# Routing weights spread by DMA for the later expert pairs of a Macaron transformer block, with a shorter run-down of the first layer

**Trace summary.** One profiled execution on the slowest core, in us unless ns is written; L12 is line 12 of the kernel. 1 busy time (PEld: TensorE's weight loads), 2 busy tenths in 40 slices (PEclk: granted clock), 3 DMA queues, 4 the chain that ended last, 5 costly groups with the idle time before them and its releaser, 6 DMA issues.

```text
span 379.2 us, 6513 instructions; the slowest of 8 cores (375.7 to 379.2 us)
## 1 busy us (share of the span) xinstructions
PE 356.4 (94%) x2129; PEld 220.4 (58%) x2129; DVE 263.2 (69%) x786; ACT 205.6 (54%) x515; POOL 167.0 (44%) x135
## 2 busy tenths in 40 slices
PE   5998999999979899999999999999789999999996
PEld 3564555677655555545554555644445677776763
DVE  0595589648766877857887877879863456877465
ACT  3381222456545776647775786646792454445443
POOL 0307600455763445564555255453600456546651
PEclk9999999999998999999999999999989999999999
DMA  7930380400000111000111221311210000000000
GB/s 180 293 119 2 157 230 2 144 23 0 2 1 0 31 29 30 30 30 1 30 57 57 56 57 57 82 32 58 91 50 29 0 1 1 2 1 28 3 0 28
DMA packets 8577, 19.19 MB, mean 51 GB/s; under 512 B 1792, under 2 KB 2688, under 8 KB 8160
## 3 DMA queue, kind: packets, MB, share of 16 engines
q1 hardware_dynamic: 7824, 18.58, 16.6%
q10 hardware_dynamic: 720, 0.20, 0.2%
HBM read 15.04 MB, written 3.74 MB: 50 GB/s over the span
## 4 chain that ended last, share of the span: by engine, by line
PE 53%; DVE 10%; ACT 7%; issue 3%; POOL 2%; DVEq 0%; POOLq 0%
PE misc_ps L815 8%; PE weights_or_transposed L793 4%; PE up_or_scores L767 4%; ACT stage L1049 4%; PE misc_ps L828 4%; PE gate_or_scores L767 3%; PE out_or_transposed L514 2%; PE out_or_transposed L516 2%; PE out_or_transposed L515 2%; PE up_or_scores L514 2%; PE weights_or_transposed L654 2%; PE qk_ps L514 2%; PE up_or_scores L516 2%; PE up_or_scores L515 2%; PE gate_or_scores L514 2%
## 5 line engine op out<-in xcount | busy, mean ns | idle before, releaser
L1138 POOL TENSOR_TENSOR hidden_lo<-hidden,hidden_hi 128x512 fp32r<-128x512 f32 x44 | 57.2, 1300 | 89.1 <-ACT hidden_hi L997 87.0
L991 ACT ACTIVATE hidden<-gate_or_scores 128x512 f32<-128x512 f32 x60 | 35.9, 598 | 77.7 <-PE gate_or_scores L516 69.2
L1439 DVE TENSOR_TENSOR hidden<-hidden,up_or_scores 128x512 f32<-128x512 f32 x60 | 41.0, 685 | 38.4 <-PE up_or_scores L516 31.4
L1203 POOL TENSOR_TENSOR swapped<-swapped,rot_k 128x512 f32<-128x512 f32 x16 | 20.4, 1278 | 49.6 <-DVE swapped L1486 49.6
L1059 ACT COPY e_cols<-weights_or_transposed 128x512 f32<-128x512 f32 (+1 forms) x48 | 25.0, 521 | 27.7 <-PE out_or_transposed L793 27.7
L1418 DVE TENSOR_TENSOR hidden<-hidden,weights_or_transposed 128x512 f32<-128x512 f32 x53 | 36.1, 682 | 5.5 <-PE weights_or_transposed L654 5.5
L815 PE MATMUL misc_ps<-e_cols,v 128*64 128x512 f32 (+3 forms) x256 | 39.1, 448 | 0.0
L1497 DVE CUSTOM_DVE_ANT_0 up_or_scores<-up_or_scores,causal 128x256 f32<-128x256 f32 (+2 forms) x64 | 30.2, 524 | 7.1 <-PE up_or_scores L767 7.0
L1497 DVE CUSTOM_DVE_ANT_0 gate_or_scores<-gate_or_scores,causal 128x256 f32<-128x256 f32 (+2 forms) x64 | 30.2, 524 | 7.0 <-PE gate_or_scores L767 7.0
L997 ACT CAST hidden_hi<-hidden 128x512 fp32r<-128x512 f32 x51 | 31.1, 614 | 4.9 <-DVE hidden L1418 2.8
L1203 POOL TENSOR_TENSOR swapped<-swapped,rot_q 128x512 f32<-128x512 f32 x16 | 20.4, 1275 | 29.6 <-DVE swapped L1486 25.4
(11 more groups left out here) (226 smaller groups left out, 871.2 us busy)
## 6 DMA issues: line engine op xcount, KB each, us to landing
inv_bc<-inv_scratch SPq DMA_DIRECT2D x32, 128.0 KB, 3.0
w_split_scratch<-w SPq DMA_DIRECT2D x3, 1024.0 KB, 7.8
w<-w_split_scratch SPq DMA_DIRECT2D x12, 256.0 KB, 3.3
stage<-in_w_ffn SPq DMA_DIRECT2D x2, 768.0 KB, 13.8
stage<-in_w_attn SPq DMA_DIRECT2D x3, 512.0 KB, 7.0
stage<-in_w_ffn SPq DMA_DIRECT2D x2, 576.0 KB, 9.5
x<-in_x SPq DMA_DIRECT2D x2, 256.0 KB, 6.4
rot_q<-in_rot_q SPq DMA_DIRECT2D x1, 512.0 KB, 14.9
```

Of the source, the lines that this page charges most:

```text
L991: nc.scalar.activation(hidden_at(k)[:], gate_ps[k % 2][:], ACT.Silu).then_inc(silu_done, 1)
L1138: tt(lo[:], hidden_at(k)[:], hi[:].bitcast(F32), ALU.subtract).then_inc(lo_up, 1)
L1203: tt(swapped[kind][:], swapped[kind][:], rot[kind][:, T:], ALU.mult).then_inc(sin_up, 1)
L1439: nc.vector.tensor_mul(h[:], h[:], up_bank(k)[:]).then_inc(up_used, 1)
```

**Timings so far.**

| | us |
|---|---|
| median of 3 runs (381.19 to 382.72) | 382.32 |
| the profiled execution | 380.97 |
| its span, slowest of 8 cores (375.7 to 379.2) | 379.2 |
| PE busy | 356.4 (94%) |
| DVE busy | 263.2 (69%) |
| ACT busy | 205.6 (54%) |
| POOL busy | 167.0 (44%) |

**Computes.**

```
x = x + 0.5 * ffn(layernorm(x))
x = x + attention(layernorm(x))      # 16 heads of 64, rotary, causal, softmax
x = x + 0.5 * ffn(layernorm(x))      # the same weights as the first
ffn(x) = shared(x) + sum over the 8 chosen of 32 experts of weight[t, e] * expert_e(x)
expert(x) = down(silu(gate(x)) * up(x))   # 64 hidden units; the shared one has 128
weight = sigmoid scores of the chosen 8 (from the best 2 of 4 groups), over their sum, times 2.5
```

**Change tried.** For pairs from p = 9, 5, 3 and 6 on in turns 0 to 3 (`SPREAD_FROM`) the selector matmul goes. PE transposes the fp32 weights once a turn, ACT copies them to `left`, SP writes them to DRAM as rows (4 DMAs a turn) and reads each pair's two rows back, each broadcast over 64 partitions (2 DMAs of 128 KB a pair), into one of 12 tiles. Eight tiles lie in the attention's `v`, four are new. Such a pair is weighed one step after its step. DVE's product with silu goes into the up bank in place, and the weighing reads that bank and writes `hidden`, or, where the low part is DVE's, the bank again. The next up_mm on a bank waits for the weighing, or for the low part there. There are two up banks after step 8, as before. ACT's high cast and the low part move to the step of the weighing, down_mm to j + 3. The run-down of the first layer ends at step 36 instead of 38, with values and scores moved up. The attention weights are cast in six pieces of 512 columns in another order, four of the low parts on POOL. Some small steps of the norm move by one or two steps. The diff, cut:

```diff
...
+SPREAD_FROM = (9, 5, 3, 6)
+V_TILES = 2 * KB
+OWN_TILES = 4
+W_TILES = V_TILES + OWN_TILES
+V_FIRST = (0, 2, 4, 6, 1, 3, 5, 7, 8, 9, 10, 11)
+OWN_FIRST = (8, 9, 10, 11, 0, 1, 2, 3, 4, 5, 6, 7)
+TILE_ORDER = (V_FIRST, V_FIRST, OWN_FIRST, OWN_FIRST)
...
 START_AT = (28, 30, 32, 34)
-VALUES_AT = (30, 32, 35, 37)
-SCORES_AT = {35: 0, 36: 1, 38: 2}
+VALUES_AT = (30, 32, 34, 36)
+SCORES_AT = {34: 0, 35: 1, 36: 2}
+LOW_ON_DVE = (27, 29, 31, 33, 65, 66, 67)
+PIECES_ON_POOL = (2, 3, 4, 5)
+PIECES_LOW_AT = (9, 10, 11, 13, 14, 15)
+PIECES_AT = ((1, 8), (1, 9), (1, 11), (1, 12), (1, 13), (1, 14))
...
-W_CASTS = ((0, 0), (1, 0), (0, 1), (1, 1), (2, None))
+W_CASTS = ((0, 0), (1, 0), (2, 0), (0, 1), (1, 1), (2, 1))
...
+def spread(j):
+    turn, p = divmod(j, STEPS)
+    return p >= SPREAD_FROM[turn]
...
 def hidden_step(j):
     turn, p = divmod(j, STEPS)
...
+    lag = 1 if spread(j) or (p == 0 and turn > 0) else LAG
...
     return max(at, turn * STEPS + FIRST_WEIGHTED[turn] + (p - 1) // CATCH_UP) if turn in FIRST_WEIGHTED else at
+def in_bank(j):
+    return spread(j) and hidden_step(j) <= j + 1
 def down_step(j):
...
     if j < WHOLE_DOWNS:
         return hidden_step(j) + 1
     runs_down = TURNS * STEPS - 1 - j < 2 * LAG
-    return hidden_step(j) + DOWN_LAG - runs_down
+    early = hidden_step(j) <= j + 1
+    at = max(hidden_step(j) + DOWN_LAG - (runs_down or early), split_step(j) + 1)
+    return at if j == WHOLE_DOWNS else max(at, down_step(j - 1))
...
 def split_step(j):
-    return hidden_step(j) + 1 if j >= WHOLE_DOWNS else None
+    if j < WHOLE_DOWNS:
+        return None
+    at = hidden_step(j) + (hidden_step(j) > j + 1)
+    return at if j == WHOLE_DOWNS else max(at, split_step(j - 1))
 def splits(j):
...
+    return j in LOW_ON_DVE
...
         v = sb("v", [P, KB, HEADS, D])
+        own_tiles = sb("own_tiles", [P, OWN_TILES, T])
...
         def up_bank(k):
             if k < FIRST_WEIGHTED[0]:
                 return (up_ps[0], up_ps[1], wbc_ps, out_ps)[k % UP_BANKS]
-            return up_ps[k % 2]
+            g, p = divmod(k, STEPS)
...
+        def product(k):
+            return up_bank(k) if in_bank(k) and low_on_dve(k) else hidden_at(k)
...
+        def w_rows_ps(r):
+            return (qk_ps if r == 2 else misc_ps)[:, 2 * P:3 * P]
...
+                def rows_to_dram(g):
+                    sp.wait_ge(rows_up, g + 1)
+                    for j in range(SUB):
+                        sp.dma_start(w_rows_dram[g * E:(g + 1) * E, j * P:(j + 1) * P],
+                                     left[j * E:(j + 1) * E, :]).then_inc(rows_out, 16)
+                    sp.wait_ge(rows_out, 16 * SUB * (g + 1))
+                def spread_weights(g, first, last):
+                    for p in range(max(first, SPREAD_FROM[g]), last + 1):
+                        k = g * STEPS + p
+                        before = tile_user_before(k)
+                        if before is not None:
+                            sp.wait_ge(hidden_up, routed(before))
+                        if g >= SEQS and tile_of(k) < V_TILES:
+                            sp.wait_ge(av_ps, 2 * HEAD_PAIRS)
...
+                            row = g * E + 2 * (p - 1) + e
+                            sp.dma_start(w_tile(k)[e * I:(e + 1) * I, :],
+                                         w_rows_dram[row:row + 1, :].broadcast_to([I, T])).then_inc(w_tile_in[tile_of(k)], 16)
...
                     a, b = BACK[i]
...
+                rows_to_dram(0)
+                spread_weights(0, 1, PAIRS)
                 sp.wait_ge(chunk_hi, len(CHUNKS))
                 sp.wait_ge(chunk_lo, len(CHUNKS))
                 for i, (a, b) in enumerate(SAVE):
...
                 sp.wait_ge(down_done, WHOLE_DOWNS)
                 for i in range(len(W_PIECES)):
                     sp.dma_start(staged_piece(i), dram["w_attn"][:, (i + 1) * WP:(i + 2) * WP]).then_inc(w_in[i], 16)
+                    if i == 0:
+                        rows_to_dram(1)
+                        spread_weights(1, 1, 8)
+                    if i == 1:
+                        spread_weights(1, 9, 11)
+                spread_weights(1, 12, PAIRS)
...
                     sp.wait_ge(w_saved[i], 16)
...
+                rows_to_dram(2)
+                spread_weights(2, 1, PAIRS)
+                rows_to_dram(3)
+                spread_weights(3, 1, PAIRS)
...
+                    nc.tensor.transpose(w_rows_ps(r), w_norm[:], ident[:])
                     for j in range(SUB):
...
                 def up_mm(k):
                     g, p = divmod(k, STEPS)
-                    need(pe, up_used, k - UP_BANKS + 1 if k < FIRST_WEIGHTED[0] else k - 1)
+                    if k >= UP_BANKS:
+                        before = up_user_before(k)
+                        if in_bank(before) and low_on_dve(before):
+                            pe.wait_ge(lo_up, splits(before))
+                        elif in_bank(before):
+                            pe.wait_ge(hidden_up, routed(before))
+                        else:
+                            pe.wait_ge(up_used, before + 1)
...
                 def first_values(c):
-                    pe.wait_ge(w_hi_up, len(W_CASTS))
-                    pe.wait_ge(w_lo_up, len(W_CASTS))
+                    pe.wait_ge(w_hi_up, 3)
+                    pe.wait_ge(w_lo_up, 3)
                     pe.wait_ge(normed, 3)
                     need(pe, v_up, c)
                     values(c, misc_ps)
...
                 def take_w_t(r):
                     act.wait_ge(w_t_in_ps, r + 1)
-                    need(act, wbc_up, (r - 1) * PAIRS)
+                    copy(left[:], w_rows_ps(r)).then_inc(rows_up, 1)
+                    need(act, wbc_up, by_matmul((r - 1) * STEPS - 1))
                     copy(w_t[r % 2][:], w_t_ps(r)[:, 0:T]).then_inc(w_t_up, 1)
...
                     if g == 1:
-                        if p == 5:
+                        if p == 3:
...
-                        if p == 9:
-                            piece_high(0)
+                        if p == 8:
                             xn_high(2)
-                            piece_high(1)
-                        if p == 11:
-                            piece_high(2)
-                            piece_high(3)
...
-                            piece_high(4)
...
+                    for c, at in enumerate(PIECES_AT):
+                        if (g, p) == at:
+                            piece_high(c)
                     if g == 2:
...
                     tt(lo[:], xn[m % 2][:], hi[:].bitcast(F32), ALU.subtract).then_inc(xn_lo_up, 1)
+                def piece_low(c):
+                    pool.wait_ge(w_hi_up, c + 1)
+                    need(pool, w_lo_up, c)
+                    tt(cast_to(c, 1), cast_from(c), cast_to(c, 0).bitcast(F32), ALU.subtract).then_inc(w_lo_up, 1)
...
                     if s == 23:
                         dve.wait_ge(raw_up, r + 1)
                         need(dve, w_t_in_ps, r)
+                        if r in IN_PSUM:
+                            nc.vector.tensor_mul(w_norm[:].rearrange("p (j e) -> p j e", e=E), raw3, inv3)
                         tt(norm3, raw3, inv3, ALU.mult)
...
                     if s == 24:
...
                 def weigh(j):
                     dve.wait_ge(up_used, j + 1)
-                    dve.wait_ge(wbc_up, routed(j))
                     h = hidden_at(j)
-                    nc.vector.tensor_mul(h[:], h[:], wbc_bank(j)[:]).then_inc(hidden_up, 1)
+                    if spread(j):
+                        dve.wait_ge(w_tile_in[tile_of(j)], 32 * uses_of_tile(j))
+                        unweighted = up_bank(j) if in_bank(j) else h
+                        nc.vector.tensor_mul(product(j)[:], unweighted[:], w_tile(j)).then_inc(hidden_up, 1)
+                    else:
+                        dve.wait_ge(wbc_up, by_matmul(j))
+                        nc.vector.tensor_mul(h[:], h[:], wbc_bank(j)[:]).then_inc(hidden_up, 1)
...
                     dve.wait_ge(hi_up, splits(j))
...
-                    nc.vector.tensor_sub(lo[:], hidden_at(j)[:], hi[:].bitcast(F32)).then_inc(lo_up, 1)
+                    nc.vector.tensor_sub(lo[:], product(j)[:], hi[:].bitcast(F32)).then_inc(lo_up, 1)
                 def ffn_step(k, own, layer):
                     g, p = divmod(k, STEPS) if own else (None, None)
                     if 0 in layer and k - 1 in SCORES_AT:
                         maxima(0, SCORES_AT[k - 1])
                     weighted = [j for j in at_step(hidden_step, k, layer) if j % STEPS > 0]
-                    for j in weighted[:-1]:
+                    last = weighted[-1:]
+                    if last and spread(last[0]) and last[0] < k:
+                        last = []
+                    for j in weighted[:len(weighted) - len(last)]:
                         weigh(j)
+                    for c, at in enumerate(PIECES_LOW_AT):
...
+                            piece_low(c)
                     if own:
```

(43 more changed lines are left out.)

51 lines of the change are left out of this document (40 added, 11 removed).

**After the run.** Run time went down by 3.1%.

The changed kernel takes **370.15 us**, the median of four runs (370.06 to 370.33), the kernel before beside it 382.42 (381.19 to 382.72). The ratio is 0.9687 with a 95% interval of 0.9671 to 0.9704: 3.1% faster, 12.3 us, where 13.0 were forecast. The two profiled executions lie 10.9 us apart, 380.97 and 370.06. The other 1.4 us is what the execution of before lay under its median. All medians here are of undisturbed executions: in some others the cores of one half of the chip were granted a lower clock (means of 0.81 to 0.96) and took 2 to 11% longer.

A forecast was written before the change was run, and what follows sets the result against it. The FFN was taken as bound by the number of matmuls on PE, except where another engine is late. 10.5 - 0.5 - 0.2 + 3.5 - 0.7 + 0.4 = 13.0 us, so 382.32 becomes 369.3 us; range 366.0 to 375.5.

The forecast's parts named there:

- 45 x 0.233 = 10.5 us off PE: All four turns: 45 of 64 weighting matmuls leave TensorE's queue, each worth its pitch of 0.233 us; 10.5 us gained.
- Run-down, 3.5 us: End of the first layer, from step 28 to the head pairs: losses of 6.6 us become 3.1; bounds 0 and 6.6.
- the queues as laid out: All engine queues written out from step 28: the last scores before the head pairs end at t = 26.1 us.
- DVE in turn 0, -0.5: Turn 0, steps 12 to 18: DVE is late, which takes 0.5 us of the gain; bounds -1.5 and +0.3.
- Turn 2, -0.2: Steps 46 to 53: DVE's routing of turn 3 and multiplies take 2.13 us a step against 2.10; 0.2 us lost.
- Turn 3 and the end, +0.4: Last three steps: PE's short waits for a single weighting bank go; 0.4 us gained.
- Transposes and copies, -0.7: Four fp32 transposes, ScalarE's copy of the rows in head pair 15 and the first copy in turn 0: 0.7 us lost.
- DMA feed, 0: Weight broadcasts through DRAM: first tile of turn 1 about on time, later ones ahead; cost 0, bound -2 us.
- up banks, 0: Two up banks held through the weighing: up to 2.1 us of routing per step is covered; cost nothing unless DVE is late.
- eat the gain: Rival: POOL's queue in steps 28 to 33 takes the 3.5 us; 372.8 us, chance 0.30 together with a DVE rival.
- The broadcasts: Rival: SP's queue and the 16 engines set the pace in turns 1 to 3; slower, 395 us, chance 0.07.
- rival 4: Clock dips on slow cores may go with idle time, giving up to 1.5 us more; 367.8 us, chance 0.10.

**Why the prediction was right, and where it missed.**

- **45 x 0.233 = 10.5 us off PE.** The pitch is right, the count was not: 12 of the 45 are in turn 1, and the seven in its run-down, put back, cost nothing, since there PE isn't what is late. 8.9 us.
- **Run-down, 3.5 us** (bounds 0 and 6.6). Mis-sized. Undoing it together with its ten weighting matmuls costs 5.65 us, and only two of these, 0.5 us, stand outside B; that leaves 5.2. That the sum came out near is luck in this part: the two errors cancel. No run takes the ten matmuls alone out of the old run-down, so how they and the order share its gain there is not shown. For the transposes of turn 1 up to the head pairs the prediction has 2.8 us for 12 matmuls and 3.5, to which comes a down matmul of turn 0 that is done earlier, 0.85 by the timeline (47.81 to 48.66), 7.15 us. The traces have 53.9 - 47.5 = 6.4 us, 0.7 less, as the stretch from the gate of step 28 took 26.8 us where the queues as laid out gave 26.1.
- **DVE in turn 0, -0.5.** Not needed. From the gate of step 12 to the transposes 21.29 us (before) became 19.86 (changed) with that down matmul more in it, so 2.3 us of work and waits went, all of 8 x 0.233 and the wait of 0.20 us:

```profile
46.17 0.48 PE L514 MATMUL gate_or_scores<-xn_hi,w 128*128 128x512 f32 x1
...
46.33 0.47 PE L622 MATMUL gate_or_scores<-xn_hi,w 128*128 128x512 f32 x1
```

- **Turn 2, -0.2.** The step that failed is the one that looked at DVE only; it also read a wait of PE at 338.46 that the earlier trace rows doesn't show. In POOL's queue, as the timeline shows, rstd stood behind four hidden_lo, since turn 2's first pairs lag two steps and the next ones one, so that they come together:

```profile
295.16 5.59 POOL L1259 TENSOR_TENSOR hidden_lo<-hidden,hidden_hi 128x512 fp32r<-128x512 f32 x4 [1.48 <-ACT hidden_hi L1122]
300.71 1.02 POOL L1251 TENSOR_TENSOR rstd<-var,minus_half 128x4 f32<-128x4 f32 x1
```

  It cost 0.78 us in the trace and gave 1.0 us back when rstd went first. D fell by 1.0 us only, though 14 weighting matmuls (3.3 us) left it, since six down matmuls (1.4 us) moved into it from E.
- **Turn 3 and the end, +0.4.** The sign was wrong. After the transposes for turn 3 PE idled five times for 0.11 to 0.23 us before, 0.76 us in all; only the longest is in the earlier trace rows, as the timeline puts waits under 0.15 us in no brackets:

```profile
342.98 0.40 PE L516 MATMUL up_or_scores<-xn_hi,w 128*128 128x512 f32 x1
343.52 0.39 PE L654 MATMUL weights_or_transposed<-w_t,sel_expert 96*128 96x512 bf16 x1
```

  Now it is 0.41 + 0.16 + 0.16 + 0.88 = 1.61 us. The first three are the single weighting bank, at the pairs that catch up, where nothing was removed (0.51 before); the last is the end of the chain through DVE, ACT and PE, which nine-matmul steps no longer cover. So 0.85 us was lost where 0.4 was to be won.
- **Transposes and copies, -0.7.** C is 161.4 us where it was 161.25 at full clock: 0.15.
- **DMA feed, 0; up banks, 0.** Both right. The bank is more than free: without it 10.4 us are lost.
- Together: 13.0 + 0.9 (turn 0) - 0.7 (turn 1) - 0.6 (rstd, beyond the 0.2 charged) - 1.25 (the end) + 0.5 (transposes) = 11.85 us. The dip in C and D cost the slowest core 0.9 us before and 1.4 now, which makes it 11.35, where 10.9 were measured; 0.2 of the rest lies ahead of step 12.
- **Rivals.** POOL does set the run-down, but it didn't eat the gain. The broadcasts leave 0.8 us of a step's 2.09 free. As rival 4 had it, dips go with idle time: the ones in the run-down, on three cores, are gone. They had cost nothing in B though, 31.7 us on cores with and without, and the one in the last head pairs came on five cores instead of two.

**What to carry to other kernels.**

Price a removed matmul at its pitch, and only in the stretches where PE is what is late: put an idle one back to see where these are. An operand that DVE reads from PSUM instead of SBUF is worth more than its own time if GpSimd works beside it. After a change that brings steps closer together, read each engine's queue for small operations that now stand behind large ones, and fill a wait of TensorE that nothing can shorten.
